# The router's logits, scores and turned gates, one group of rows later among the first layer's experts

## The diff under test

TensorE's logits of the last group move from before `up(1)` to after it, and the turning of the gates from after `down(0)` to after `down(1)`. VectorE's `gate_weights` is cut in two: the scores (bias, the largest two, differences, mask) now stand after the second group's second remainder, and what needs the exponentials after that group's fourth. ScalarE's exponential moves from after the first group's units to after the second's, and the copy of the turned gates from the second unit of the third group to the second of the fourth. No operation is added or taken away.

```diff
--- before.py
+++ after.py
@@ -886,11 +886,13 @@
                         up(e, b, k)
                         if first(e) and k == 0:
                             ln.tensor(t, tr_ps, ident[:], NG - 1)
-                            for j in range(NG):
+                            for j in range(NG - 1):
                                 gate.tensor_logits(t, tr_ps[:, 0, :], xnT, ln.xnT_done, j)
+                        if first(e) and k == 1:
+                            gate.tensor_logits(t, tr_ps[:, 0, :], xnT, ln.xnT_done, NG - 1)
                         if k:
                             down(e, b, k - 1)
-                        if first(e) and k == 1:
+                        if first(e) and k == 2:
                             gate.tensor_turn(t, tr_ps[:, 1, :], ident[:])
                         if k == 0 and not first(e):
                             down(e - 1, 1 - b, NG - 1)
@@ -933,8 +935,9 @@
                         if first(e) and unit == KF - 1:
                             round_inner(e, unit)
                             rows.scalar(a, tr_ps, NG - 1)
+                        if first(e) and unit == 2 * KF - 1:
                             gate.scalar_exp(a)
-                        if first(e) and unit == 2 * KF + 1:
+                        if first(e) and unit == 3 * KF + 1:
                             gate.scalar_turned(a, tr_ps[:, 1, :])
                     round_inner(e, UNITS - 1)
 
@@ -945,7 +948,7 @@
                 ln.statistics(v, x, NB - GB)
                 ln.normalise(v, x, NG - 1)
 
-                def gate_weights():
+                def gate_scores():
 
                     v.wait_ge(small_in, 48)
                     v.wait_ge(gate.logits, NG)
@@ -959,6 +962,8 @@
                                     ALU.subtract).then_inc(gate.away_done, 1)
                     gate.then(v, v.tensor_tensor(gate.kept[:], gate.logit[:],
                                                  gate.top[:, :, 1:2].broadcast_to([P, NB, E]), ALU.is_ge))
+
+                def gate_weights():
                     v.wait_ge(gate.exped, 1)
                     gate.then(v, v.tensor_tensor(gate.kept[:], gate.kept[:], gate.expd[:], ALU.mult))
                     gate.then(v, v.tensor_reduce(gate.total[:], gate.kept[:], AX.X, ALU.add))
@@ -1010,8 +1015,11 @@
                     for k in range(NG):
                         for c in range(KF):
                             rest_inner(e, k * KF + c)
+                            if first(e) and k == 1 and c == 1:
+                                gate_scores()
                         if first(e) and k == 0:
                             rows.vector(v, NG - 1)
+                        if first(e) and k == 1:
                             gate_weights()
 
                         if k:
```

## What the kernel has to compute

```python
def _L0_ffn_ref(x, W1, b1, W2, b2, Wr, br):      # the stage of the change: E = 8, D = 128, H = 512, 2048 rows
    xf = x.reshape(-1, D)
    logits = xf @ Wr + br
    topv, _ = lax.top_k(logits, TOPK)                # TOPK = 2
    masked = jnp.where(logits >= topv[:, TOPK - 1:TOPK], logits, -jnp.inf)
    weights = jax.nn.softmax(masked, axis=-1)
    h = jax.nn.gelu(jnp.einsum('td,edh->eth', xf, W1) + b1[:, None, :], approximate=False)
    expert_out = jnp.einsum('eth,ehd->etd', h, W2) + b2[:, None, :]
    out = jnp.einsum('etd,te->td', expert_out, weights)
    return out.reshape(B, S, D)
...
x = x + _L0_xattn_ref(_layernorm(x), ctx_1024, ctx_1024, ...)
x = x + _L0_ffn_ref(_layernorm(x), L0_ffn_W1, L0_ffn_b1, L0_ffn_W2, L0_ffn_b2, L0_ffn_Wr, L0_ffn_br)
x = x + _L1_xattn_ref(_layernorm(x), ctx_1024, ctx_1024, mask, ...)
x = x + _L1_ffn_ref(_layernorm(x), ...)
```

## The kernel as it stood

| what | before |
|---|---|
| median of 3 runs | 782.64 us (779.48 to 785.55) |
| the profiled execution's own time | 781.95 us |
| its span in the profile | 780.2 us |
| busy share: PE, PEld, DVE, ACT, POOL | 84%, 65%, 68%, 61%, 42% |
| granted TensorE clock, whole span | 0.93 |
| the first layer's experts | about 159 to 355 us of the span |

### One profiled run, no edit

How to read it: one execution, slowest core, us unless ns; L and a number is a source line. 1 busy time by engine, 2 the same in 40 slices (tenths; PEclk the granted TensorE clock), 3 DMA queues, 4 the chain that set the end, 5 groups by cost and what they waited for, 6 DMA issues and landing times. The chain is left out here.

```text
span 780.2 us, 15881 instructions
## 1 busy us (share of the span) xinstructions
PE 653.8 (84%) x5159; PEld 504.6 (65%) x5159; DVE 534.2 (68%) x1129; ACT 476.7 (61%) x1162; POOL 331.5 (42%) x323
## 2 busy tenths in 40 slices
PE   4487887579999999994997998888888699799990
PEld 2355666368788888883785777677767456466660
DVE  8777998875879888876765687777879443233332
ACT  3456676458778787872454888777677534244440
POOL 4367887850315133102221545476485414423332
PEclk9858999769999999997999999999899999899995
DMA  4697554113999983204000111130210111111105
GB/s 128 142 257 158 117 116 92 18 57 73 175 175 176 170 150 76 55 1 148 1 0 1 50 51 50 47 111 14 86 37 12 32 29 49 52 37 37 40 23 163
DMA packets 121740, 62.52 MB, mean 80 GB/s; under 512 B 66098, under 2 KB 110005, under 8 KB 121536
## 3 DMA queue, kind: packets, MB, share of 16 engines
q1 hardware_dynamic: 96000, 45.71, 25.2%
q10 hardware_dynamic: 23392, 11.60, 10.1%
q0 software_dynamic: 2272, 4.24, 1.6%
HBM read 41.11 MB, written 19.83 MB: 78 GB/s over the span
## 5 line engine op out<-in xcount | busy, mean ns | idle before, releaser
L976 DVE TENSOR_TENSOR b_in_lo<-b_inner,b_in_hi 128x512 fp32r<-128x512 f32 x128 | 100.9, 822 | 38.9 <-ACT b_in_hi L912 38.7
L924 ACT ACTIVATE b_inner<-b_up,b_b_now 128x512 f32<-128x512 f32 x128 | 87.4, 686 | 32.2 <-PE b_up L677 30.3
L1643 POOL TENSOR_TENSOR f_prob<-f_expd,f_rtotal 128x512 f32<-128x512 f32 x64 | 66.7, 1042 | 75.2 <-DVE f_rtotal L1854 72.7
L1786 ACT ACTIVATE f_expd<-f_s,f_negmax 128x128 f32<-128x128 f32 x256 | 90.6, 378 | 11.7 <-DVE f_negmax L1846 11.6
L557 POOL TENSOR_TENSOR a_prob<-a_expd,a_rtotal 128x1024 f32<-128x1024 f32 x32 | 76.1, 2377 | 31.8 <-DVE a_rtotal L489 21.6
L912 ACT ACTIVATE b_in_hi<-b_inner 128x512 fp32r<-128x512 f32 x128 | 79.8, 632 | 0.0
L2018 POOL DMA_INDIRECT expert_rows<-d_y,qk x39 | 38.0, 974 | 88.8 <-DVE d_y L2161 86.1
L2154 DVE TENSOR_TENSOR d_inner<-d_relu,d_u 128x512 f32<-128x512 f32 x39 | 26.8, 688 | 65.6 <-PE d_u L2046 63.2
L668 POOL TENSOR_TENSOR b_w_hi<-b_w,b_zeros 128x512 fp32r<-128x512 f32 x14 | 22.2, 1584 | 108.2 <-DMA b_w<-in_W_dram 67.5
L1694 PE MATMUL f_t<-ident,f_prob 128*128 128x128 f32 x256 | 41.4, 285 | 23.7 <-POOL f_prob L1643 22.9
L1786 ACT ACTIVATION_READ_ACCUMULATOR f_expd<-f_s,f_negmax 128x1 f32 x256 | 56.1, 219 | 0.0
(11 more groups left out here) (276 smaller groups left out, 1690.4 us busy)
## 6 DMA issues: line engine op xcount, KB each, us to landing
routed_rows<-b_empty ACTq DMA_DIRECT2D x1, 8385.0 KB, 91.9
b_gate_rows<-gate_rows SPq DMA_DIRECT2D x8, 1024.0 KB, 15.3
kn<-k_parts SPq DMA_DIRECT2D x16, 288.0 KB
qn<-q_parts SPq DMA_DIRECT2D x16, 288.0 KB
b_w<-in_W_dram SPq DMA_DIRECT2D x14, 256.0 KB, 17.3
qk<-routed_rows SPq DMA_DIRECT2D x39, 65.0 KB, 1.8
qk<-in_Wg_dram SPq DMA_DIRECT2D x8, 256.0 KB, 2.8
qk<-in_Wu_dram SPq DMA_DIRECT2D x8, 256.0 KB, 3.1
```

Of the source, the lines that this page charges most:

```text
L924: a.activation(inner[:, k % 2, c, :], up_ps[:, c, :], ACT.Gelu, bias=b1_now[:, b, c:c + 1]).then_inc(innered, 1)
L976: v.tensor_tensor(in_lo[:, k % 2, c, :], inner[:, k % 2, c, :], in_hi[:, k % 2, c, :].bitcast(F32), ALU.subtract).then_inc(in_lo_done, 1)
L1643: g.tensor_tensor(prob[:, q % 2, :, :], expd[:, q, :, :], rtotal[:, q, :].unsqueeze(2).broadcast_to([P, HQ, T]), ALU.mult).then_inc(probed, 1)
L1786: ins = a.activation(expd[:, q, j, :], s_ps[:, q, j, :], ACT.Exp, bias=negmax[:, q, j:j + 1], accum_out=total[:, q, j:j + 1])
```

## Timing with the edit

New time over old: 0.9958, so close to no change.

The kernel after takes 779.69 us (median of 18 runs, 775.1 to 782.21) against 783.04 us (18 runs beside them) before: ratio 0.9958, 95% interval 0.9941 to 0.9975, so 3.35 us or 0.4% faster.

What follows compares the result with a forecast made beforehand. TensorE was taken to set the pace around the change: about 4.7 us gained, 0.7 and 0.5 us given back, leaving 3.5, less 1 us for gate rows. The 2.5 to 3 us left gave 779.8 us, 8 times in 10 between 774.5 and 784.5.

Steps and rivals of the forecast that it cites:

- the last normalised rows: First expert's second group on TensorE: the 2.25 us wait for these rows goes, as they are ready before the second up-projection ends.
- The pace: Second up-projection on TensorE: without the wait ahead of it, it runs at its quick pace, another 2.47 us gained.
- What comes back: Part of the about 4.7 us lost again: 0.7 us for the fourth remainder and 0.5 us for the gates, leaving 3.5 us.
- the fourth low part: Second group's fourth remainder, which comes late for TensorE's down-projection: an estimated 0.7 us of waiting.
- 0.5 us for the gates: TensorE waits 0.5 us more for the gates ahead of their turning.
- The gate rows: Loaded rows VectorE uses ahead of the remainders TensorE wants next: a wait for their landing was taken to cost 1 us.
- Passed through to the end: The remaining 2.5 to 3 us should reach the end, since TensorE stays busy to the end of the stage.

## Review

### Why the prediction was right in its sum, and where its steps missed

The prediction was 779.8 us, between 774.5 and 784.5, most likely within 1%. Measured were 779.69 us, 0.4% under the kernel before (ratio 0.9958, 0.9941 to 0.9975). The time is right, and of its steps some held, one had an incomplete reason and one term was not there.

**The main cause.** TensorE no longer waits 2.25 us for the last normalised rows, whose logits now stand behind the second up-projection instead of ahead of it. That came out as predicted. To it comes a quicker pace of the matmuls around it, 2.45 us on the second up-projection and 0.83 us on the last logits and the first down-projection in the profiled execution; 1.27 us are given back further on. That makes 4.19 us up to the second expert's start, where the prediction had 3.5; the 0.83 us were not in its sum. With everything but the last logits moved, the wait was back (1.95 us) and the gain was gone: the second expert started 0.68 us later than before, and the time was 1.0006 of the kernel before (0.9985 to 1.0028), although ScalarE's idle time ahead of the exponentials was gone too; so that idle time was never the cost.

**The rest of the change makes the place for it.** With the last logits moved alone TensorE waited for the gates instead, 0.84 us in one execution and 2.49 us in another, and only 1.90 and 1.65 us were gained. Moving scores, exponentials and turning one group later gains nothing alone and about 2 us together with the logits.

**The pace: right size in one execution, with an incomplete reason.** The prediction put the slow second up-projection (5.26 us against 2.79) down to the wait ahead of it, and counted on 2.47 us once the wait was gone. The profiled execution showed 2.45, and in the kernel before the granted clock did fall only behind the wait. But the pace also falls without a wait. With the wait filled by ten more logit matmuls, TensorE was busy without a gap and ran at a granted clock of 0.50, half speed, all the same; its pace had fallen already within the 24 short logit matmuls ahead of the filler. And a second execution of the same changed kernel, with no wait ahead of it, took 4.19 us for the up-projection that took 2.81 in the first. So this term varies from execution to execution: 1.07 us in one, 2.45 in the other. That the profiled pair showed nearly the forecast 2.47 is in part luck.

In one comparison the wait still cost pace beyond its own length. This second execution and the one with only the last logits put back differ just in where those logits stand, and in both the clock fell within the 24 short matmuls, 7.5 and 7.4 us after the stage's first matmul. Without the wait it was full again at 10.9 us, with the wait and the logits behind it at 17.7. The gain of the whole change up to the second expert varied less than its pace term, 3.58 and 4.19 us, since a TensorE that comes later finds the low part and the gates ready and does not wait. The Trainium skill, "TensorE: Matmul & The Clock Gate", Part 1 (What's actually happening), says that the count of slow matmuls at a kernel's start differs between runs of one kernel; the traces show the like in the middle of one, with 4.19 and 2.81 us for the same twelve matmuls.

**What comes back: named rightly.** 0.7 us of waiting for the fourth low part was estimated, and 0.69 us measured; 0.5 us for the gates, and 0.16 us measured; with the gaps around them 1.27 us were given back, against 1.2 in the sum. Both waits hang on ScalarE's exponentials with their two table loads of 1.28 us. In the second execution of the changed kernel, with its slower up-projection, neither wait was there and only 0.09 us were given back.

**The gate rows: a term that was not there.** The prediction took 1 us off because VectorE would wait for the gate rows. They were issued 1.35 us later than before, counted from the stage's start (about 0.6 was expected), and still VectorE began its product at 199.43 us with no idle time, 9.4 us after the issue. The bound of 14.9 us between issue and use that the profile before gave was only an upper one.

**Passed through to the end, with a loss not shown to be the change's.** Of the 4.19 us, 3.19 reached the end of the stage in the profiled execution, near the 3.35 us between the medians. One loss is a wait of 0.70 us in a later expert, where VectorE's subtractions took 1.45 us each instead of 0.69 while GpSimd was splitting weights; that the overlap causes it is read from the trace, not tested. In the second execution of the changed kernel that wait was not there, and 3.85 us were gained at the end of the stage. A wait of 0.73 us stands at the same place with the wait for the rows filled, where no work was moved, and in both executions with the last logits alone. So it comes and goes between executions, and the one trace of the kernel before happens to lack it. Against the forecast gain of 2.5 to 3 us, then, 0.7 us more at the second expert's start and the row term of 1 us that was not needed stand on one side, and 1 us lost by the end of the stage on the other. Besides, the kernel before measured 783.04 us beside the change and not the 782.64 from which the forecast started. That the time came out within 0.2 us of 779.8 is luck.

**Open.** Why the pace falls in one execution and not in another was not settled. The traces show one sign of it: in the four executions in which it fell within or just behind the 24 short matmuls, with no wait ahead, the clock had risen 4.0 to 5.7 us after the stage's first matmul, and in the three in which it lasted through them, 2.8 to 3.7 us after. No run sets when it rises. With the logits spread among the up-projection's chunks the pace held and the gain was 4.19 us in one execution, but the clock had risen at 3.9 us there, and the median, 779.99 us against 780.64 for the changed kernel beside it, is no clear difference. The profiled executions are one or two of each kernel, so how often the pace falls is open as well.

### What to carry to other kernels

Where an engine that sets the pace waits for a small side computation in the middle of its order, put that piece behind the next large block, and move its consumers back as well: alone, the first step gained about 1.8 us here and only turned the wait into one for the gates; with the consumers moved it gained about 3.9. Where matmuls run at half speed behind a wait, do not conclude that the wait alone did it: look at whether the clock fell before the wait or behind it, and in more than one execution. And before a price is put on a transfer, find out when it lands; a use that does not wait gives only an upper bound.

### What the runs showed of the hardware

A TensorE that the profile books as busy all the time can still fall to the lower clock. In the kernel with the wait filled, 4.00 of 4.00 us were booked as busy with 128x8 matmuls, and the granted clock was 0.50. Seven executions have 24 such matmuls in a row. In four of them (the wait filled, the last logits alone, everything but the last logits, and the changed kernel a second time) the clock fell while they ran or within about half a microsecond behind them, with no wait ahead. In two it was full through them and fell only behind a wait: 2.25 us in the kernel before, and 2.49 us in the other execution with the last logits alone, where the 32 matmuls of the turning then took 4.05 us instead of 2.46. In the first execution of the changed kernel it did not fall; its waits were 0.69 and 0.16 us.
